# Expert weights issued from ScalarE's queue, time-mix weights scaled by ScalarE, and a decay step moved, in a one-core Perceiver block

## The chip, the core and the metric

The kernel runs on one core of one Trainium2 chip. The metric is the device time of one execution in microseconds; the kernel before took 1017.66 us (median of three executions, 1012.83 to 1019.77). Engine names here are those of the profile: PE is TensorE, ACT is ScalarE, DVE is VectorE, POOL is GpSimd, SP is SyncE. Each engine takes its instructions strictly in the order in which its program was written.

## The reference

One block over 64 sequences of 32 tokens of width 256 (2,048 tokens), in three sublayers with residual sums:

```
x = x + cross_attention(layernorm(x), ctx)       # 1 head, 257 context keys a sequence plus its own, LoRA on q, k, v, o
x = x + rwkv_and_moe(layernorm(x)):
    xn = ln(x); xx = shift(xn)
    xk, xv, xr = xn*mu + xx*(1-mu)               # one mu for each of k, v, r
    k, v, r = xk@Wk, xv@Wv, sigmoid(xr@Wr)
    wkv = running weighted mean of v (max, exp, scan over the 32 tokens)
    x = x + (r*wkv)@Wo
    8 experts, 2 for each token: sigmoid(xr_e@eWr) * (relu(xk_e@eWk)^2 @ eWv)
x = x + geglu_moe(layernorm(x))                  # a shared expert and 1 of 8 for each token
```

All values are float32. The second sublayer's expert weights are eWk (8 x 256 x 512), eWv (8 x 512 x 256) and eWr (8 x 256 x 256), 10 MB in all.

## The kernel before

Tokens are cut into G = 16 chunks of 128. The first block of the kernel is a software pipeline of STEPS = 25 steps, s = 0 to 24, written out by hand; each engine has its own loop over s (`mix_sync`, `mix_pool`, `mix_tensor`, `mix_scalar`, `mix_vector`). In step s chunk s is in attention, chunk s-2 closes its attention, chunks s-3 to s-6 are in the time mix, chunks s-7 to s-9 in the routing for the first experts. From step MOE_AT = 20 on each step also carries one step of the expert pipeline (`moe_tensor`, `moe_scalar`, `moe_vector`, `moe_pool`), which has 39 tiles of 128 rows. After this block come a combine block with the second router, a routing block and the second expert block with 23 tiles; the change does not touch them.

The places that the change and the prediction's steps touch:

- Time-mix weights. `mixed_w[:, i, k, h]` holds Wk, Wv, Wr, each scaled by mu (h = 0) and by 1-mu (h = 1). `mixed_weights(i)` makes four products of 128x256 for one i. POOL does them (L673), i = 0 in step 0, i = 1 and 2 in step 1, behind `time_mix_constants`. The first reader is PE's `keys(0)` in step 4.
- `decay()` is two small ACT instructions in step 0 (L1082, L1084). It waits for the late load `ld_y`; ACT's `hidden(1)` (L1048) and `softmax(0)` (L1066) stand behind it. `time_mix_constants` on POOL waits for its result.
- In the steps' own chain ACT does, among others, `out_T` (L1078), `scaled_in` (L1112), `prob_T` (L1072), `norm_out` (L1098), `exponents` (L1119 to L1129), `query_key` (L1055, L1056), `copy_in` (L1092), `hidden`, `router` (L1144), `softmax`.
- SP's queue carries, in step s: the context keys, `store_normed(g)` (L579, L582) for chunk g = s-7, the expert weights, and in step 19 `moe_pick` (L342 to L344), twelve small table reads into `pick`. `store_normed` is one DMA of 128 rows and four of 31 rows, 1 KB a row. The expert weights go in six DMAs: eWk experts 0 to 5 (3,072 KB, L585) and eWr 0 to 5 (1,536 KB, L594) in step 16; eWk 6, 7 (1,024 KB) and eWv 0 to 4 (2,560 KB, L589) in step 17; eWv 5 to 7 (1,536 KB) and eWr 6, 7 (512 KB) in step 18.
- POOL's `gather(n)` (L358, L360) waits for `pick`. Gathers 0 to 2 stand in POOL's step 19, ahead of `rstd3(13)` (L728 to L732) of step 20.
- PE's `turned(n)` of the expert pipeline is L397, `hidden` L408, `receptance` L423, `down` L436. Its `router(g)` is L912 and L914, `ranks` L978 and L979, `normed_T` L842, `totals()` L984. DVE's `tile_map()` starts at L1353 and waits for `totals()`; it stands ahead of DVE's expert step 4, whose first instruction is L531.

The semaphore waits that order these are the usual ones: a counter of the producer is waited for by the consumer. One is quoted, since the change adds two to PE's side of it:

```
            def keys(n):
                if n == 0:
                    pe.wait_ge(po_mix, 4)
```

Of the kernel before, what the change touches and what calls it, by code (L numbers as in the profile page):

```python
# [5 lines left out]
P = 128  # L6
# [54 lines left out]
def perceiver_block(nc, x_in, ctx_n, ctx_t, w_att, lora, early_in, late_in, w_mix,  # L61
# [22 lines left out]
    with cx, nc.allow_non_contiguous_dma(reason="per-channel vectors, one element a partition"):  # L84
# [182 lines left out]
        def sems1(names):  # L267
# [18 lines left out]
        ac_zin, ac_xn, ac_eb, ac_e, ac_er, ac_z3, ac_zT, ac_lb, ac_lg = sems1(  # L286
            "ac_zin ac_xn ac_eb ac_e ac_er ac_z3 ac_zT ac_lb ac_lg")
# [102 lines left out]
        def moe_tensor(pe):  # L390
# [36 lines left out]
            def down(n):  # L427
                e = pe.value_load(expert1[0:1, n:n + 1], min_val=0, max_val=E - 1)
                if n == 0:
                    pe.wait_ge(dv_ev, G)  # L430
                    pe.wait_ge(ld_moe[3], 16)
                    pe.wait_ge(ld_moe[4], 16)
                pe.wait_ge(m_dsq, n + 1)
                need(pe, m_dy, n)
                for f in range(FKC):
                    last = nc.tensor.matmul(bMY[:, 0:D], hT[:, n % 2, f * P:(f + 1) * P],  # L436
                                            ewv_sb[:, e, f * D:(f + 1) * D], start=f == 0, stop=f == FKC - 1)
                last.then_inc(m_py, 1)
# [11 lines left out]
        def moe_scalar(act):  # L450
            def copies(n):
                if n == 0:
                    act.wait_ge(pe_z, G)
                    act.wait_ge(pe_r, G)
                    act.wait_ge(dv_x1, G)
                    act.wait_ge(ld_moe[2], 16)
                    act.wait_ge(ld_moe[3], 16)
                mapped(act, n)
                act.wait_ge(m_pa, n + 1)
                need(act, m_dx, n - 1)  # L460
                nc.scalar.activation(prevT[:, n % 2], bMT[:, 0:KD * P], ACT.Copy).then_inc(m_ap, 1)
                e = act.value_load(expert1[0:1, n:n + 1], min_val=0, max_val=E - 1)
                need(act, m_ph, n - 1)
                nc.scalar.activation(wk_e[:, n % 2], ewk_sb[:, e], ACT.Copy).then_inc(m_awk, 1)  # L464
# [102 lines left out]
        def mix_sync(sp):  # L567
# [15 lines left out]

            def load_k(lo, hi, i):
                sp.dma_start(ewk_sb[:, lo:hi].rearrange("p e (k f) -> p e k f", k=KD),  # L585
                             eWk[lo:hi].rearrange("e (k p) f -> p e k f", p=P)).then_inc(ld_moe[i], 16)

            def load_v(lo, hi, i):
                sp.dma_start(ewv_sb[:, lo:hi].rearrange("p e (k f) -> p e k f", k=FKC),  # L589
                             eWv[lo:hi].rearrange("e (k p) f -> p e k f", p=P)).then_inc(ld_moe[i], 16)  # L590

            def load_r(lo, hi, i):
                sp.wait_ge(dv_x1, 2 * hi)
                sp.dma_start(ewr_sb[:, lo:hi].rearrange("p e (k f) -> p e k f", k=KD),  # L594
                             eWr[lo:hi].rearrange("e (k p) f -> p e k f", p=P)).then_inc(ld_moe[i], 16)
# [12 lines left out]
            for s in range(STEPS):  # L608
# [5 lines left out]
                if s == 0:  # L614
                    sp.wait_ge(po_mix, 1)
                    sp.dma_start(rows_e.rearrange("(b s) d -> b s d", s=S)[:, 0, 0:D], zero_rows[:]).then_inc(zero_out, 16)
                    sp.dma_start(tab_e.rearrange("(p f) o -> p (f o)", p=P), zero_tab[:]).then_inc(zero_tab_out, 16)
                if g is not None:
                    store_normed(g)
                if s == G:  # L620
                    sp.wait_ge(pe_s, G)
                    load_k(0, 6, 2)
                    load_r(0, 6, 0)
                if s == G + 1:
                    sp.wait_ge(dv_o, G)
                    load_k(6, E, 3)
                    load_v(0, 5, 3)
                if s == G + 2:
                    sp.wait_ge(dv_x1, G)
                    load_v(5, E, 4)  # L630
                    load_r(6, E, 1)
# [11 lines left out]
        def mix_pool(pool):  # L643
# [25 lines left out]

            def mixed_weights(i):  # L670
                for k in range(KD):
                    for h, m in enumerate((mu, one_mu)):
                        last = nc.gpsimd.tensor_scalar(mixed_w[:, i, k, h], mixed_w[:, i, k, 1], m[:, i, k:k + 1],  # L673
                                                       None, ALU.mult)
                last.then_inc(po_mix, 1)
# [87 lines left out]
            for s in range(STEPS):  # L763
# [18 lines left out]
                if s == 0:  # L782
                    time_mix_constants()
                    mixed_weights(0)
                if s == 1:
                    mixed_weights(1)
                    mixed_weights(2)
# [10 lines left out]
        def mix_tensor(pe):  # L798
# [162 lines left out]
            def keys(n):  # L961
                if n == 0:
                    pe.wait_ge(po_mix, 4)
# [27 lines left out]
            for s in range(STEPS):  # L991
# [31 lines left out]
                if s == LAG - 1:  # L1023
                    router_bias()
                if g is not None:
# [3 lines left out]
                if s >= MOE_AT:  # L1029
                    moe(s - MOE_AT)  # L1030
# [3 lines left out]
        def mix_scalar(act):  # L1034
# [8 lines left out]
            nc.scalar.preload_act_table(ACT.Exp)  # L1043

# [35 lines left out]
            def decay():  # L1080
# [3 lines left out]
                nc.scalar.mul(wneg[:], wexp[:], -1.0).then_inc(wneg_done, 1)  # L1084

# [62 lines left out]
            for s in range(STEPS):  # L1148
# [16 lines left out]
                if s == 0:  # L1165
# [7 lines left out]
                if s == LAG - 1:  # L1173
                    router_bias()
                if g is not None:
# [5 lines left out]
                if s >= MOE_AT:  # L1181
                    moe(s - MOE_AT)
# [923 lines left out]
```

## Time and profile before

| what | us |
|---|---|
| median of three executions | 1017.66 (1012.83 to 1019.77) |
| the profiled execution, its own time | 1014.11 |
| span of the profiled execution | 1012.3 |
| PE busy / weight loads | 898.9 / 815.5 |
| DVE, POOL, ACT busy | 424.4, 308.9, 294.3 |
| mean granted clock of PE | 0.948 of 2.4 GHz |

The profiled execution's time lies 1.8 us above its span and 3.6 us below the median. PE is busy for 89% of the span. In the profile's forty slices of 25.3 us PE's busy share is lowest, two and three tenths, in the two slices from 278 to 329 us.

### The profile page before, as it was taken

Reading aid. Unit: us, or ns where it says so; the run is one execution under the profiler, and the core shown is the slowest. Engines: PE = TensorE matmul, PEld = TensorE weight load, DVE = VectorE, ACT = ScalarE, POOL = GpSimd, SP = SyncE. Lnnn points to the kernel's source line nnn. Section 1 sums busy time; section 2 is a strip of 40 time slices with the busy share of each in tenths; the row PEclk is TensorE's granted clock in tenths of the full one; section 3 lists DMA queues with packets and bytes.
Section 4 is the critical chain, followed back from the end, with each engine's and each line's share of the span. In section 5 each row is a group of like instructions: output and inputs, shape, how many; then the busy total and the mean of one; then the engine's idle time right before and its main releaser. Section 6 shows DMA issues by size and latency. Waiting matters only on the chain. (4 is left out here: it accounts for less than half of the span.)

```text
span 1012.3 us, 19824 instructions
## 1 busy us (share of the span) xinstructions
PE 898.9 (89%) x6726; PEld 815.5 (81%) x6726; DVE 424.4 (42%) x1173; ACT 294.3 (29%) x665; POOL 308.9 (31%) x547
## 2 busy tenths in 40 slices
PE   5799999999723898999995999995999999999994
PEld 4577787888722788999984999994899999999993
DVE  2346766767842556555542333336111111111113
ACT  1345555545412444544531111110111111111110
POOL 1823456656515422343203322220210100100006
PEclk8899999999875899999997999997999999999998
DMA  9844545652862232325311111110699898899715
GB/s 349 260 176 163 186 121 173 149 118 38 219 216 55 64 77 67 90 85 182 111 43 58 48 32 32 31 47 11 232 347 324 298 330 317 299 310 328 260 59 166
DMA packets 100417, 163.75 MB, mean 162 GB/s; under 512 B 12488, under 2 KB 78664, under 8 KB 98152
## 3 DMA queue, kind: packets, MB, share of 16 engines
q1 hardware_dynamic: 81392, 115.82, 35.6%
q0 software_dynamic: 7552, 19.56, 7.7%
q10 hardware_dynamic: 11392, 27.34, 7.2%
q8 instruction: 46, 0.75, 0.3%
q14 instruction: 35, 0.29, 0.1%
HBM read 146.08 MB, written 16.60 MB: 161 GB/s over the span
## 5 line engine op out<-in xcount | busy, mean ns | idle before, releaser
L1697 PEld LDWEIGHTS bank<-zT_f,we 128*128 128x128 f32 x1472 | 167.9, 192 | 1.9 <-ACT zT_f L1985 0.7
L1697 PE MATMUL bank<-zT_f,we 128*128 128x128 f32 x1472 | 168.2, 275 | 0.5 <-ACT zT_f L1985 0.5
L1714 DVE TENSOR_TENSOR hT_f<-bank,act_g 128x512 f32<-128x512 f32 x78 | 53.8, 691 | 227.9 <-PE bank L1697 208.2
L1706 ACT ACTIVATE act_g<-bank 128x512 f32<-128x512 f32 x78 | 46.6, 597 | 320.8 <-PE bank L1697 320.8
L1697 PE MATMUL bank<-zT_c,a_x 128*128 128x128 f32 x1024 | 121.3, 280 | 0.3 <-PEq L1527 0.3
L1697 PEld LDWEIGHTS bank<-zT_c,a_x 128*128 128x128 f32 x1024 | 119.1, 196 | 0.8 <-issue 0.7
L863 PE MATMUL bank<-arena_b,mixed_w 128*128 128x128 f32 x768 | 94.2, 281 | 0.0
L863 PEld LDWEIGHTS bank<-arena_b,mixed_w 128*128 128x128 f32 x768 | 91.9, 197 | 1.1 <-issue 0.4
L1721 PE MATMUL bank<-we,hT_f 128*128 128x256 f32 x368 | 83.2, 379 | 0.0
L408 PE MATMUL bank<-arena_b,arena_a 128*128 128x128 f32 x624 | 79.1, 282 | 2.6 <-DVE hT L546 2.6
L408 PEld LDWEIGHTS bank<-arena_b,arena_a 128*128 128x128 f32 x624 | 75.8, 198 | 3.0 <-DVE arena_b L538 3.0
L1721 PEld LDWEIGHTS bank<-we,hT_f 128*128 128x128 f32 x368 | 68.1, 190 | 8.3
L436 PE MATMUL bank<-arena_a,hT 128*128 x312 | 73.8, 379 | 0.7 <-DVE arena_a L552 0.7
L1721 PE MATMUL bank<-mixed_w,hT_f 128*128 128x256 f32 x256 | 61.5, 395 | 5.8 <-DVE hT_f L1714 5.8
L436 PEld LDWEIGHTS bank<-arena_a,hT 128*128 128x128 f32 x312 | 59.2, 190 | 9.1 <-issue 1.1
L1926 POOL COPY pick_f<-table 128x1 uint32 (+1 forms) x23 | 4.3, 186 | 186.3 <-PE bank L1947 159.0
L1721 PEld LDWEIGHTS bank<-mixed_w,hT_f 128*128 128x128 f32 x256 | 49.7, 200 | 13.2 <-DVE hT_f L1714 6.5
L538 DVE SCALAR_TENSOR_TENSOR arena_b<-arena_b,mu_e 128x128 f32<-128x128 f32 x156 | 45.2, 352 | 6.5 <-issue 6.3
L358 POOL COPY mu_e<-late 128x4 f32 x39 | 7.3, 187 | 126.1 <-DVE arena_b L538 101.4
L464 ACT ACTIVATE arena_a<-arena_a 128x1024 f32 x39 | 41.3, 1059 | 10.3 <-issue 10.3
L360 POOL DMA_INDIRECT arena_a<-rows_e,pick x39 | 38.3, 983 | 18.1 <-issue 18.1
L423 PE MATMUL bank<-xz,arena_b 128*128 x156 | 40.7, 384 | 0.0
(279 smaller groups left out, 1304.5 us busy)
## 6 DMA issues: line engine op xcount, KB each, us to landing
we<-in_W_dram SPq DMA_DIRECT2D x69, 1024.0 KB, 7.5
arena_a<-in_ctx_n_dram ACTq DMA_DIRECT2D x16, 1152.0 KB, 8.3
arena_a<-in_ctx_t_dram SPq DMA_DIRECT2D x16, 1028.0 KB, 9.7
rows_y<-arena_a ACTq DMA_DIRECT2D x39, 128.0 KB, 1.7
arena_a<-in_eWk_dram SPq DMA_DIRECT2D x1, 3072.0 KB, 19.8
rows_f<-yr ACTq DMA_DIRECT2D x23, 128.0 KB, 6.1
arena_a<-in_eWv_dram SPq DMA_DIRECT2D x1, 2560.0 KB, 18.7
rows_e<-arena_b SPq DMA_DIRECT2D x16, 128.0 KB
```

The lines of the kernel that those rows point to most:

```text
L358: nc.gpsimd.tensor_copy(mu_e[:, n % NM], cm_mu[:, :, e]).then_inc(m_mu, 1)
L360: nc.gpsimd.indirect_dma_start(out=pair[:, n % NM], out_offset=None, in_=rows, in_offset=bass.IndirectOffsetOnAxis(ap=pick[:, n], axis=0)) ...
L408: last = nc.tensor.matmul(bMH[:, f * P:(f + 1) * P], wk_e[:, n % 2, k * FK + f * P:k * FK + (f + 1) * P], xk[:, n % 2, k * P:(k + 1) * P], ...
L423: last = nc.tensor.matmul(bMR[:, 0:D], xr[:, n % 2, k * P:(k + 1) * P], ewr_sb[:, e, k * D:(k + 1) * D], start=k == 0, stop=k == KD - 1)
L436: last = nc.tensor.matmul(bMY[:, 0:D], hT[:, n % 2, f * P:(f + 1) * P], ewv_sb[:, e, f * D:(f + 1) * D], start=f == 0, stop=f == FKC - 1)
L464: nc.scalar.activation(wk_e[:, n % 2], ewk_sb[:, e], ACT.Copy).then_inc(m_awk, 1)
L538: last = nc.vector.scalar_tensor_tensor(o[:, n % 2, h], diffT[:, n % 2, h], mu_e[:, n % NM, i, k:k + 1], prevT[:, n % 2, h], ALU.mult, ALU ...
L863: last = nc.tensor.matmul(of_seq(bank[:, m * P:(m + 1) * P]), mixed_w[:, i, k, h, m * P:(m + 1) * P], xn[n % 2][:, k, :, 1 - h:1 - h + S], ...
L1697: last = nc.tensor.matmul(bank[half][:, f * P:(f + 1) * P], w12[:, i, k, col0:col0 + P], zT[:, k], start=k == 0, stop=k == KD - 1)
L1706: nc.scalar.activation(act_g[:, half], bU[half][:], ACT.Gelu).then_inc(self.ac_g, 1)
L1714: nc.vector.tensor_tensor(hT[:, parity, half * HH:(half + 1) * HH].rearrange("p f t -> p (f t)"), bG[half][:], act_g[:, half], ALU.mult).t ...
L1721: last = nc.tensor.matmul(bY[parity][:, 0:D], hT[:, parity, f], w3[:, f], start=f == 0, stop=f == HC - 1)
```

## The change

- The six loads of expert weights are issued by ACT in place of SP: eWk 0 to 5 at the end of ACT's step 16; eWk 6, 7, eWv 0 to 4 and eWr 0 to 5 at the end of step 17; eWv 5 to 7 and eWr 6, 7 at the end of step 18. The two loads that share semaphore `ld_moe[3]` (eWk 6, 7 and eWv 0 to 4) are waited for with 32 where it was 16.
- The twelve products of the time-mix weights are done by ACT with `activation(Copy, scale=...)` at the end of step 2, and not by POOL in steps 0 and 1. A new semaphore `ac_mix` tells PE.
- `decay()` and `time_mix_constants` move from step 0 to step 1; SP's two stores of zeros, which wait for the latter, from step 0 to step 2.
- On PE and ACT the expert step stands ahead of `router(g)` in steps 20 to 24 (on PE ahead of `totals()` as well), and no longer behind it.

The diff, cut to its core (the bodies of `load_k`, `load_v` and `load_r` are the same with `act` for `sp`):

```diff
                 if n == 0:
                     pe.wait_ge(dv_ev, G)
-                    pe.wait_ge(ld_moe[3], 16)
+                    pe.wait_ge(ld_moe[3], 32)
                     pe.wait_ge(ld_moe[4], 16)
...
                     act.wait_ge(ld_moe[2], 16)
-                    act.wait_ge(ld_moe[3], 16)
+                    act.wait_ge(ld_moe[3], 32)
...
                 if n < G:
                     load_keys(n)
-                if s == 0:
+                if s == 2:
                     sp.wait_ge(po_mix, 1)
...
                 if g is not None:
                     store_normed(g)
-                if s == G:
-                    sp.wait_ge(pe_s, G)
-                    load_k(0, 6, 2)
-                    load_r(0, 6, 0)
-                if s == G + 1:
-                    sp.wait_ge(dv_o, G)
-                    load_k(6, E, 3)
-                    load_v(0, 5, 3)
-                if s == G + 2:
-                    sp.wait_ge(dv_x1, G)
-                    load_v(5, E, 4)
-                    load_r(6, E, 1)
                 if s == MOE_AT - 1:
                     moe_pick(sp, range(TA))
...
-                if s == 0:
+                if s == 1:
                     time_mix_constants()
-                    mixed_weights(0)
-                if s == 1:
-                    mixed_weights(1)
-                    mixed_weights(2)
                 if s == 2:
                     routing_constants()
...
                 if n == 0:
-                    pe.wait_ge(po_mix, 4)
+                    pe.wait_ge(ac_mix, 3)
+                    pe.wait_ge(po_mix, 1)
                 pe.wait_ge(ac_xn, n + 1)
...
                 if s == LAG - 1:
                     router_bias()
+                if s >= MOE_AT:
+                    moe(s - MOE_AT)
                 if g is not None:
                     router(g)
                 if s == STEPS - 1:
                     totals()
-                if s >= MOE_AT:
-                    moe(s - MOE_AT)
...
+            def mixed_weights(i):
+                act.wait_ge(po_mix, 1)
+                for k in range(KD):
+                    for h, m in enumerate((mu, one_mu)):
+                        last = nc.scalar.activation(mixed_w[:, i, k, h], mixed_w[:, i, k, 1], ACT.Copy, scale=m[:, i, k:k + 1])
+                last.then_inc(ac_mix, 1)
...
-                if s == 0:
+                if s == 1:
                     decay()
...
+                if s >= MOE_AT:
+                    moe(s - MOE_AT)
                 if g is not None:
                     router(g)
                 if a is not None:
                     softmax(a)
                 if N3 <= s + 2 < G:
                     load_values(s + 2)
-                if s >= MOE_AT:
-                    moe(s - MOE_AT)
+                if s == 2:
+                    for i in range(3):
+                        mixed_weights(i)
+                if s == G:
+                    act.wait_ge(pe_s, G)
+                    load_k(0, 6, 2)
+                if s == G + 1:
+                    act.wait_ge(dv_o, G)
+                    load_k(6, E, 3)
+                    load_v(0, 5, 3)
+                    load_r(0, 6, 0)
+                if s == G + 2:
+                    act.wait_ge(dv_x1, G)
+                    load_v(5, E, 4)
+                    load_r(6, E, 1)
```

What this does to the order of instructions, at three places. First ACT at the turn from step 2 to step 3. Before, `softmax(2)` and a load of context values are followed at once by `out_T(1)` (the fourth row) and `scaled_in(0)`:

```order
L1140 ACTIVATE b_row<-bank 1x8 [waits pe_lb]
L1066 ACTIVATE arena_a,ssum<-bank,snm 128x289 [waits dv_o,pe_pt,dv_max]
L1040 DMA arena_a<-in_ctx_n_dram 128x2304 [waits dv_o]
L1078 ACTIVATE arena_a<-bank 128x256 [waits pe_ot]
L1112 ACTIVATE arena_b<-bank,late 128x4x32 [waits pe_z,po_set]
L1112 ACTIVATE arena_b<-bank,late 128x4x32
```

After (softmax is L1044, `out_T` L1056, and the products are L1068; eight more of them stand where the dots are in the program, not shown):

```order
L1044 ACTIVATE arena_a,ssum<-bank,snm 128x289 [waits dv_o,pe_pt,dv_max]
L1005 DMA arena_a<-in_ctx_n_dram 128x2304 [waits dv_o]
L1068 ACTIVATE mixed_w<-mixed_w,late 128x256 [waits po_mix]
L1068 ACTIVATE mixed_w<-mixed_w,one_mu 128x256
...
L1068 ACTIVATE mixed_w<-mixed_w,late 128x256
L1068 ACTIVATE mixed_w<-mixed_w,one_mu 128x256
L1056 ACTIVATE arena_a<-bank 128x256 [waits pe_ot]
```

Twelve ACT instructions now stand between `softmax(2)` and `out_T(1)`.

Second, ACT at the end of step 17: before, `router(10)` (L1144) is followed by `scaled_in(15)` (L1112) and `norm_out(11)` (L1098):

```order
L1134 ACTIVATE arena_b<-bank,r_low 128x256 [waits dv_den2,pe_r]
L1136 ACTIVATE arena_b<-arena_b,r_low 128x256
L1144 ACTIVATE logits<-bank 128x8 [waits pe_l]
L1112 ACTIVATE arena_b<-bank,late 128x4x32 [waits pe_r,pe_z]
L1112 ACTIVATE arena_b<-bank,late 128x4x32
L1098 ACTIVATE arena_b<-a_x,rs 128x256 [waits po_ei,pe_e,po_r3]
```

After (router is L1129, `scaled_in` L1097, `norm_out` L1083):

```order
L1121 ACTIVATE arena_b<-arena_b,r_low 128x256
L1129 ACTIVATE logits<-bank 128x8 [waits pe_l]
L1011 DMA arena_a<-in_eWk_dram 128x4x512 [waits dv_o]
L1015 DMA arena_a<-in_eWv_dram 128x20x256
L1020 DMA xz<-in_eWr_dram 128x12x256 [waits dv_x1]
L1097 ACTIVATE arena_b<-bank,late 128x4x32 [waits pe_r,pe_z]
L1097 ACTIVATE arena_b<-bank,late 128x4x32
L1083 ACTIVATE arena_b<-a_x,rs 128x256 [waits po_ei,pe_e,po_r3]
```

Three loads, 5,120 KB, now stand ahead of `scaled_in(15)`; the same way one stands at the end of step 16 and two at the end of step 18.

Third, PE in step 20. Before, `ranks(12)` and `router(13)` come ahead of the first expert tile's transposes (L397):

```order
L978 MATMUL bank<-mask,before_m 128x8 [waits dv_prod,dv_dk,po_sum,dv_mask]
L979 MATMUL bank<-earlier,ones_m 128x8
L912 MATMUL bank<-b_row,ones_row 128x8 [waits ac_lg,ac_pt,ac_zT,ac_lb]
L914 MATMUL bank<-r_wg,arena_b 128x8 x2
L397 MATMUL bank<-ident,arena_a 128x128 [waits ac_exp,m_got0]
L397 MATMUL bank<-ident,arena_a 128x128 x3
```

After (`ranks` is L943 and L944, `router` L876 and L878):

```order
L943 MATMUL bank<-mask,before_m 128x8 [waits dv_prod,dv_dk,po_sum,dv_mask]
L944 MATMUL bank<-earlier,ones_m 128x8
L397 MATMUL bank<-ident,arena_a 128x128 [waits ac_exp,m_got0]
L397 MATMUL bank<-ident,arena_a 128x128 x3
L876 MATMUL bank<-b_row,ones_row 128x8 [waits ac_lg,ac_pt,ac_zT,ac_lb]
L878 MATMUL bank<-r_wg,arena_b 128x8 x2
```

The transposes have moved ahead of the router; in step 24 `totals()` has likewise moved behind a whole expert step of 18 matmuls and transposes.

## Rows read from the trace of the kernel before

**Rows 1.** Busy time by stretch: us of the stretch, each engine, granted clock, DMA share, GB/s.

```profile
80.00:240.00 160.00, 155.41 (x1407) 130.25 (x1405) 112.48 (x321) 84.39 (x243) 87.06 (x163) 1.00 0.49 136
...
300.00:304.00 4.00, 0.00 (x0) 0.00 (x0) 0.00 (x0) 0.00 (x0) 0.00 (x0) 0.50 0.08 24
```

**Rows 2.** Who waited for whom from 240 to 370: us in total, times, longest.

```profile
PE bank L842 <- ACT arena_b L1098: 35.3, 4, 28.3
ACT arena_b L1098 <- POOL rs L732: 32.4, 3, 28.3
```

**Rows 3.** Timeline of POOL at the gap: start us, us, what, [idle before <-releaser].

```profile
308.13 0.18 POOL L358 COPY mu_e<-late 128x4 f32 x1 [24.62 <-DMA pick<-tab_e]
```

**Rows 4.** Timeline of SP's queue, 247 to 315: start us, us to issue.

```profile
247.15 1.53 SPq L582 DMA_DIRECT2D rows_e<-arena_b  x4
248.73 0.40 SPq L585 DMA_DIRECT2D arena_a<-in_eWk_dram  x1
249.18 7.57 SPq L594 DMA_DIRECT2D xz<-in_eWr_dram  x1
...
271.64 1.27 SPq L585 DMA_DIRECT2D arena_a<-in_eWk_dram  x1
...
276.85 7.79 SPq L579 DMA_DIRECT2D rows_e<-arena_b  x1
...
296.36 5.00 SPq L582 DMA_DIRECT2D rows_e<-arena_b  x4
302.46 12.53 SPq L344 DMA_DIRECT2D pick<-tab_e  x12
```

**Rows 5.** Timeline of ACT, 252 to 281.

```profile
252.83 0.16 ACT L1144 ACTIVATE logits<-bank 128x8 f32<-128x8 f32 x1
...
265.19 0.80 ACT L1112 ACTIVATE arena_b<-bank,late 128x128 f32<-128x128 f32 x2
...
268.94 0.42 ACT L1119 ACTIVATE arena_b<-arena_b 128x256 f32<-128x256 f32 x1 [2.47 <-DVE arena_b L1246]
...
280.51 0.42 ACT L1119 ACTIVATE arena_b<-arena_b 128x256 f32<-128x256 f32 x1 [3.17 <-DVE arena_b L1246]
```

**Rows 6.** Timeline of ACT in the first steps.

```profile
26.41 0.20 ACT L1082 ACTIVATE wexp<-late 128x2 f32<-128x2 f32 x1 [6.62 <-DMA t_wo<-in_w_mix_dram]
...
27.06 0.50 ACT L1066 ACTIVATE arena_a<-bank,snm 128x289 f32<-128x289 f32 x1
...
46.56 0.51 ACT L1092 ACTIVATE arena_b<-a_x,rs 128x256 f32<-128x256 f32 x1 [4.32 <-issue]
...
46.98 0.36 ACT L1048 ACTIVATE arena_a<-bank 128x256 f32<-128x256 f32 x1
...
47.89 0.38 ACT L1078 ACTIVATE arena_a<-bank 128x256 f32<-128x256 f32 x1
```

**Rows 7.** Timelines of DVE and POOL in the first steps.

```profile
25.70 0.15 DVE L1210 TENSOR_SCALAR snm<-smx 128x1 f32<-128x1 f32 x1
...
43.04 0.18 DVE L1232 BATCH_NORM_AGGREGATE mv<-st 128x2 f32<-128x6 f32 x1
...
44.02 0.30 POOL L710 TENSOR_SCALAR rs<-mv 128x1 f32<-128x1 f32 x1
```

**Rows 8.** Timeline of PE: the same sixteen matmuls in step 3 and in step 4.

```profile
49.17 3.41 PE L854 MATMUL bank<-arena_a 128*128 128x128 f32 x16
...
61.20 2.05 PE L854 MATMUL bank<-arena_a 128*128 128x128 f32 x16
```

**Rows 9.** Timelines of PE and DVE in steps 20 to 24.

```profile
315.81 0.56 PE L912 MATMUL bank<-b_row,ones_row 1*128 1x8 f32 x2 [0.49 <-issue]
...
317.18 1.09 PE L397 MATMUL bank<-ident,arena_a 128*128 128x128 f32 x4
...
349.55 0.17 PE L984 MATMUL bank<-earlier,ones_m 128*128 128x8 bf16 x1
...
354.01 0.42 DVE L531 TENSOR_TENSOR arena_b<-bank,arena_b 128x256 f32<-128x256 f32 x1
```

More of the change, by code:

```diff
@@ L285, in perceiver_block @@
             "pe_z pe_k pe_vv pe_r pe_x pe_e pe_l pe_lb pe_rank pe_tot")
-        ac_zin, ac_xn, ac_eb, ac_e, ac_er, ac_z3, ac_zT, ac_lb, ac_lg = sems1(
-            "ac_zin ac_xn ac_eb ac_e ac_er ac_z3 ac_zT ac_lb ac_lg")
+        ac_mix, ac_zin, ac_xn, ac_eb, ac_e, ac_er, ac_z3, ac_zT, ac_lb, ac_lg = sems1(
+            "ac_mix ac_zin ac_xn ac_eb ac_e ac_er ac_z3 ac_zT ac_lb ac_lg")
         dv_dk, dv_aa, dv_ev, dv_den2, dv_rw, dv_x2, dv_mv, dv_mask, dv_prod, dv_slot, dv_map = sems1(
@@ L582, in store_normed @@
                     sp.dma_start(rows_e[r + 1:r + S, 0:D], ei[j * S:j * S + S - 1, n % EI]).then_inc(ei_out[n % EI], 16)
[L584 to L595, printed above, removed]
             load_x(0)
@@ L668, in time_mix_constants @@
                 nc.gpsimd.memset(w_tab[:].rearrange("p k (j s) -> p (k j) s", s=S)[:, :, S - 1:S], NEG).then_inc(po_mix, 1)
[L670 to L675, printed above, removed]
             def routing_constants():
@@ L1043, in mix_scalar, with load_k, load_v, load_r @@
             nc.scalar.preload_act_table(ACT.Exp)
+            def load_k(lo, hi, i):
+                act.dma_start(ewk_sb[:, lo:hi].rearrange("p e (k f) -> p e k f", k=KD),
+                             eWk[lo:hi].rearrange("e (k p) f -> p e k f", p=P)).then_inc(ld_moe[i], 16)
+            def load_v(lo, hi, i):
+                act.dma_start(ewv_sb[:, lo:hi].rearrange("p e (k f) -> p e k f", k=FKC),
+                             eWv[lo:hi].rearrange("e (k p) f -> p e k f", p=P)).then_inc(ld_moe[i], 16)
+            def load_r(lo, hi, i):
+                act.wait_ge(dv_x1, 2 * hi)
+                act.dma_start(ewr_sb[:, lo:hi].rearrange("p e (k f) -> p e k f", k=KD),
+                             eWr[lo:hi].rearrange("e (k p) f -> p e k f", p=P)).then_inc(ld_moe[i], 16)
             def hidden(n):
```

## The prediction

> **What bounds the kernel now.** I read the busy times by stretch first. From 80 to 240 us PE works 155.4 of 160 us at the full clock [rows 1]; the steps of the attention pipeline are bound by PE there, so what the start loses or wins is carried on to the end of the stretch and nothing absorbs it. From 300 to 304 us PE does nothing, at the lower clock of 1.2 GHz, and the DMA engines are 0.08 busy at 24 GB/s [rows 1]: neither compute nor bandwidth is the limit there.
>
> The waits of 240 to 370 us name the chain. PE's `normed_T` waited for ACT's `norm_out`, once for 28.3 us; `norm_out` waited as long for POOL's `rstd3` [rows 2]. POOL had no wait of its own for `rstd3`: it stood behind `gather(0)`, which waited 24.62 us, from 283.5 to 308.13, for `pick` [rows 3]. The pick is issued by SP, and SP's queue shows why it came late: chunk 12's rows were ready at 283.5, but SP was still issuing chunk 11's stores and expert weights; chunk 12's last four stores were issued from 296.36 to 301.36 and the first pick at 302.46 [rows 4]. Issuing costs little when the queue is empty (four stores in 1.53 us, 3,072 KB in 0.40) and much behind a large load (7.57 us, 7.79 us) [rows 4].
>
> So there are two places: a start, where ACT, POOL and DVE hand work to PE in small steps, and the gap before the first expert tile.
>
> **The start, step 0 to step 3.** `decay()` held ACT until 26.41 waiting for a load, and `softmax(0)` started at 27.06 [rows 6], though its maximum was ready at 25.85 [rows 7]. With decay later it starts at 25.9: 1.1 us won on the chain. POOL's twelve products (0.9 us each) held `rstd1(0)` until 44.02, while DVE had its input ready at 43.22 [rows 7]: 0.8 us. A slower DVE instruction beside POOL's work I put at another 0.4. Sum 2.3 us won before ACT's `softmax(2)`.
>
> ACT then has twelve products of 128x256. The nearest row is `copy_in`, the same shape with a scale from memory: 0.51 us, the next instruction starting 0.42 us later [rows 6]. Twelve times 0.42 is 5.0 us. Nothing hides them: before, `out_T(1)` began at 47.89 right behind `softmax(2)` [rows 6], and PE's next transposes, and behind them all of its step 3, wait for `out_T(1)`. Net loss 5.0 - 2.3 = 2.7 us. PE idles longer than before there. Its sixteen matmuls of step 3 took 3.41 us where those of step 4, at 2.4 GHz, took 2.05 [rows 8]; a longer stretch at 1.2 GHz costs perhaps 0.6 more. **Start: +3.3 us**, between +1 (half of the products covered) and +6.
>
> **The gap, if ACT lost nothing.** Without weights in SP's queue chunk 12's stores are issued at 283.5 in 1.9 us (0.4 + 1.53) [rows 4], the first table read follows 1.1 us later as before (301.36 to 302.46) [rows 4], and takes the 5.7 us of before, from 302.46 to 308.13 [rows 3, 4]: `gather(0)` at 292.2, 16 us earlier.
>
> **What ACT loses.** A load issued by ACT holds everything behind it on ACT. The step 16 load costs 0.4, and ACT has slack there. In step 17 ACT issues eWk 6, 7, eWv 0 to 4 and eWr at 265.3 (where `scaled_in(15)` stood, 265.19 [rows 5]). Lower bound 1.2 us, three times 0.4. Upper bound: before, from the issue of the same first two until whatever stood third was issued, SP spent 13.0 us (271.64 to 276.85 + 7.79 = 284.64) [rows 4]. There the queue also held chunk 10's four stores of 31 rows; ACT's does not. I take 8. Of these 2.4 fall into ACT's wait for DVE, 2.47 us ahead of `exponents(14)` [rows 5]: 5.6 us late. Behind ACT wait PE's `normed_T`, `ranks`, the time-mix matmuls, then DVE, POOL and chunk 12's rows: all 5.6 late. In step 18 two more loads cost 0.8 to 5; I take 1, within ACT's next wait of 3.17 us [rows 5]. The weights land well before tile 0: issued between 253 and 283. **Gap: -16 + 5.6 = -10.4 us**; with both lower bounds about -15, with both upper bounds -16 + 10.6 + 1.8 = -3.6.
>
> One rule of the Trainium skill bears on the four stores of 31 rows. From 300 to 304 us the DMA engines were 0.08 busy [rows 1], little more than one sixteenth, while these stores were in the queue. "DMA: Bandwidth & Descriptors", section "Why a DMA increments its semaphore by 16 and not by 1", says that a DMA is spread over the largest number of engines up to 16 that divides its slowest dimension on both sides; 31 rows would go to one engine. By that rule one engine remains a meeting place of stores and weights whichever queue they come from, and the sum would lie nearer to -3.6 than to -15; the trace agrees as far as the 0.08 goes.
>
> **Expert step ahead of the router, steps 20 to 24.** Before, tile 0's transposes stood behind the router's matmuls, 315.81 against 317.18 [rows 9]. Moving them ahead brings the expert step, and POOL's next gather behind it, up to 1.9 us forward in each of steps 20 to 22 (the router's four matmuls and the wait for its input; ACT's copy moves likewise); the chain then runs through `router(15)` behind the expert step, so about 3.3 us are left by step 23. Step 24 gives them back: `totals()`, at 349.55 [rows 9], moves behind an expert step of about 5.0 us, and DVE's `tile_map`, which ended as its expert step began at 354.01 [rows 9], now holds that step. PE's next tile comes 4.1 us later against it. Net **+0.8 us**, between -3 and +3.
>
> **The sum.** +3.3 - 10.4 + 0.8 = -6.3 us. The profiled execution's own time of 1014.1 becomes 1007.8. It lay 3.6 us below the median; from the median 1017.7 the same sum gives **1011.4 us**. The stores of zeros and the routing constants are cost at nothing: SP has no other work between its key loads, and their readers come steps later. A measurement of this kernel can tell about 1% (10 us) from no change.
>
> **The rivals.**
> - *ACT's queue never fills.* For: 3,072 KB went out in 0.40 us. Against: 7.79 us behind 2,560 KB [rows 4]. Then the gap shrinks by 15: 3.3 - 15 + 0.8 = -11, 1007 us. Chance 0.2.
> - *ACT is held as SP was.* The upper bounds: 3.3 - 3.6 + 0.8 = +0.5, 1018 us. For: these are the same transfers. Chance 0.2.
> - *The transfers bound the gap, not their issue.* The pick lands when one DMA engine has worked off its share, from either queue; the gap stays, and the start's loss remains: +4.1, 1022 us. For: the 0.08 of rows 1, and the pick's 5.7 us. Against: 24.6 us of waiting while SP issued. Sentence by itself: the Trainium skill, "DMA: Bandwidth & Descriptors", section "Issuing engines are not separate DMA queues", says that issuing from several engines saves only the issue time, usually small; by it the saving would be near none, but the rows show issue times of 5 to 8 us. Chance 0.1.
> - *Slower.* ACT is held the full 13.0 us in step 17, before that 7.6 behind the step 16 load, and SP's stores still take 6 us as they meet weights on the same engine (5.00 for four against 1.53 [rows 4]). Loss 10.6 + 1.8 + 7.6 + 4.4 = 24.4 against a gain of 16: +8.4 + 4.1 = +12.5, 1030 us. It decides once ACT's and SP's losses pass 22 us; even is at 11.9. Chance 0.1.
>
> My forecast has 0.4. Its own range, from the bounds, is 1006 to 1017. Down to the first rival and up to the third, with some room for the spread of executions: 1004 to 1023. Faster by over 1% (below 1007.5): half and more of the first rival, a part of mine, 0.22. Slower by over 1% (above 1027.8): 0.07. Within 1%: 0.71.
>
> **What would show it.** In the changed profile: `softmax(0)` at 25.9; twelve ACT products of 0.42 in a row and `out_T(1)` near 50.5; PE's step 4 about 3 us later. On ACT's queue the third load of step 17 issuing for about 7 us. On SP four stores in 1.5 to 2 us and the first pick near 295 (before: 302.5) after allowing for the start's shift; POOL's wait for it down from 24.6 to some 10 us. A gap of PE, on its 28 us of before, of 17 to 19. PE idle after step 24 for about 4 us. It is wrong if issuing on ACT holds ACT for more than 12 us in all, if the pick still lands near 308, or if the ACT products are hidden.

## The result, and the profile after

The changed kernel takes 1024.79 us (median of seven executions, 1022.08 to 1028.73), the kernel before 1017.66 (1012.83 to 1020.08) in the same session: 1.0083 times as long, 95% interval 1.0057 to 1.0109. It is slower by 0.8%, where 6.3 us less were forecast. The time lies above the range (1004 to 1023). The profiled execution has its own time of 1024.79 and a span of 1022.7, against 1014.11 and 1012.3: 10.4 us of span to explain, some 3 of them because the profiled execution of before was a quick one.

**The start** came out as worked out. The timeline of ACT, changed kernel (start us, us, what):

```profile
25.82 0.50 ACT L1044 ACTIVATE arena_a<-bank,snm 128x289 f32<-128x289 f32 x1 [2.46 <-DVE snm L1210]
...
44.50 0.51 ACT L1077 ACTIVATE arena_b<-a_x,rs 128x256 f32<-128x256 f32 x1 [3.50 <-DVE a_x L1236]
...
45.89 0.49 ACT L1068 ACTIVATE mixed_w<-mixed_w,late 128x256 f32<-128x256 f32 x1
...
50.27 0.50 ACT L1068 ACTIVATE mixed_w<-mixed_w,one_mu 128x256 f32<-128x256 f32 x1
50.67 0.36 ACT L1056 ACTIVATE arena_a<-bank 128x256 f32<-128x256 f32 x1
```

`softmax(0)` starts at 25.82 (forecast 25.9), `copy_in(0)` at 44.50, 2.1 us before that of [rows 6] (2.3 forecast), the twelve products fill 4.8 us (5.0), and `out_T(1)` is 2.8 us late. PE idles 5.39 us for it, 0.56 before, and does its sixteen matmuls of step 3 (timeline of PE) more slowly than in [rows 8] (3.41):

```profile
52.46 3.78 PE L818 MATMUL bank<-arena_a 128*128 128x128 f32 x16
```

**The gap** did not shrink. Timelines of SP's queue, of ACT with its queue, and of POOL:

```profile
250.81 0.35 SPq L579 DMA_DIRECT2D rows_e<-arena_b  x1
251.20 1.52 SPq L582 DMA_DIRECT2D rows_e<-arena_b  x4
...
297.33 0.34 SPq L579 DMA_DIRECT2D rows_e<-arena_b  x1
297.71 5.47 SPq L582 DMA_DIRECT2D rows_e<-arena_b  x4
304.29 13.67 SPq L344 DMA_DIRECT2D pick<-tab_e  x12
```

```profile
268.81 0.38 ACTq L1011 DMA_DIRECT2D arena_a<-in_eWk_dram  x1
...
269.21 0.60 ACTq L1015 DMA_DIRECT2D arena_a<-in_eWv_dram  x1
269.85 11.46 ACTq L1020 DMA_DIRECT2D xz<-in_eWr_dram  x1
281.42 0.81 ACT L1097 ACTIVATE arena_b<-bank,late 128x128 f32<-128x128 f32 x2 [12.09 <-issue]
...
290.96 4.18 ACTq L1020 DMA_DIRECT2D xz<-in_eWr_dram  x1
295.27 0.60 ACT L1083 ACTIVATE arena_b<-a_x,rs 128x256 f32<-128x256 f32 x1 [4.47 <-issue]
```

```profile
312.33 0.18 POOL L358 COPY mu_e<-late 128x4 f32 x1 [14.87 <-DMA pick<-tab_e]
```

Reading them against [rows 3 to 5]: chunk 9's four stores are 4.05 us later than in [rows 4] (251.20 against 247.15), so the start's loss, 3.7 at the end of those sixteen matmuls, arrives whole. These four took 1.52 us with nothing else in the DMA engines. ACT is then held 12.09 us in step 17 and 4.47 in step 18. Chunk 12's rows come to SP at 297.33. POOL's wait for the pick has fallen from 24.62 to 14.87 us as hoped, but `gather(0)` is at 312.33 against 308.13: 4.2 us late, which is what the start made it, and nothing is won. From chunk 12's rows to the first pick SP now takes 6.96 us where it took 19.0 (283.5 to 302.46): 12.0 us won. Against it, the rows are ready 9.8 us later than the start alone makes them, behind ACT's hold, and the pick takes 8.04 us in place of 5.67 from its issue to `gather(0)`, 2.4 us more. SP won 12.0 us; ACT and the pick lost 12.2.

Behind that hold PE stood idle for 13.08 us (timeline of PE), and the stretch table (columns as in [rows 1]) has its clock at 0.50, that is at 1.2 GHz:

```profile
282.76 0.69 PE L806 MATMUL bank<-ident,arena_b 128*128 128x128 f32 x2 [13.08 <-ACT arena_b L1083]
```

```profile
272.00:288.00 16.00, 5.24 (x27) 5.18 (x28) 7.38 (x27) 3.99 (x11) 4.80 (x8) 0.50 1.06 283
```

**Steps 20 to 24.** Timeline of PE of the changed kernel, and then the same place of the kernel before:

```profile
349.90 0.60 PE L397 MATMUL bank<-ident,arena_a 128*128 128x128 f32 x4
...
354.72 0.17 PE L949 MATMUL bank<-earlier,ones_m 128*128 128x8 bf16 x1
358.97 0.63 PE L397 MATMUL bank<-ident,arena_a 128*128 128x128 f32 x4 [4.08 <-DVE arena_b L531]
360.87 3.75 PE L408 MATMUL bank<-arena_b,arena_a 128*128 128x128 f32 x16 [1.27 <-DVE hT L546]
364.42 1.91 PE L423 MATMUL bank<-xz,arena_b 128*128 x4
366.12 2.35 PE L436 MATMUL bank<-arena_a,hT 128*128 x8
368.31 0.60 PE L397 MATMUL bank<-ident,arena_a 128*128 128x128 f32 x4
```

```profile
349.57 0.63 PE L397 MATMUL bank<-ident,arena_a 128*128 128x128 f32 x4
...
354.58 0.63 PE L397 MATMUL bank<-ident,arena_a 128*128 128x128 f32 x4
356.48 2.02 PE L408 MATMUL bank<-arena_b,arena_a 128*128 128x128 f32 x16 [1.27 <-DVE hT L546]
358.34 1.03 PE L423 MATMUL bank<-xz,arena_b 128*128 x4
359.20 1.89 PE L436 MATMUL bank<-arena_a,hT 128*128 x8
360.93 0.60 PE L397 MATMUL bank<-ident,arena_a 128*128 128x128 f32 x4
```

Tile 4's transposes start at 349.90 against 349.57: the 4.2 us behind have been won back to 0.3. Then `totals()` (L949) comes at 354.72, PE idles 4.08 us for DVE as foreseen, and what was not foreseen: the matmuls of this tile, 28 of them, run at the lower clock, 3.75, 1.91 and 2.35 us in place of 2.02, 1.03 and 1.89, 3.1 us more. The clock did not fall in the 4.08 us themselves: it is 1.00 from 359 to 360, where the four transposes take 0.63 us as before, and 0.50 from 361 on, behind the 1.27 us of waiting that both kernels have. Tile 6 is 7.4 us late.

The rest of the 10.4: 1.7 us at tile 14, where PE idles the same short times in both kernels (1.28 us in the rows below) and the same sixteen matmuls take 2.89 us in one and 2.02 in the other (0.9 us, the rest in the matmuls behind them); and 1.3 us spread over the blocks behind, where the program is the same.

```profile
410.47 2.89 PE L408 MATMUL bank<-arena_b,arena_a 128*128 128x128 f32 x16 [1.28 <-DVE hT L546]
```

```profile
403.08 2.02 PE L408 MATMUL bank<-arena_b,arena_a 128*128 128x128 f32 x16 [1.28 <-DVE hT L546]
```

### The profile page after: what moved, and what is told of

Same layout as the page of the kernel before. It is cut to its first block and busy times, and to the rows that moved or that the text cites. A ratio compares the mean times of both kernels' runs of the same rounds, so it can differ in the third digit from the quotient of the medians.

```text
span 1022.7 us, 19824 instructions
## 1 busy us (share of the span) xinstructions
PE 908.0 (89%) x6726; PEld 823.2 (80%) x6726; DVE 425.9 (42%) x1173; ACT 298.4 (29%) x677; POOL 297.9 (29%) x535
## 5 line engine op out<-in xcount | busy, mean ns | idle before, releaser
L827 PE MATMUL bank<-arena_b,mixed_w 128*128 128x128 f32 x768 | 96.6, 285 | 0.0
L827 PEld LDWEIGHTS bank<-arena_b,mixed_w 128*128 128x128 f32 x768 | 94.3, 201 | 1.1 <-issue 0.4
L408 PE MATMUL bank<-arena_b,arena_a 128*128 128x128 f32 x624 | 81.9, 288 | 2.6 <-DVE hT L546 2.6
L408 PEld LDWEIGHTS bank<-arena_b,arena_a 128*128 128x128 f32 x624 | 78.4, 204 | 3.0 <-DVE arena_b L538 3.0
L464 ACT ACTIVATE arena_a<-arena_a 128x1024 f32 x39 | 41.3, 1058 | 10.4 <-issue 10.4
```

What stands on the lines that cost most here:

```text
L408: last = nc.tensor.matmul(bMH[:, f * P:(f + 1) * P], wk_e[:, n % 2, k * FK + f * P:k * FK + (f + 1) * P], xk[:, n % 2, k * P:(k + 1) * P], ...
L827: last = nc.tensor.matmul(of_seq(bank[:, m * P:(m + 1) * P]), mixed_w[:, i, k, h, m * P:(m + 1) * P], xn[n % 2][:, k, :, 1 - h:1 - h + S], ...
```

## The experiments

Ratios are to the kernel before, run in the same session on the same chip; comparing two of them carries about 0.35 points of uncertainty (0.1 point is 1 us). Compare ratios and not medians: the kernel before had medians from 1014.65 to 1017.66 us in the five sessions. "It" is the changed kernel.

| kernel | median us | ratio | 95% interval |
|---|---|---|---|
| changed kernel | 1024.79 | 1.0083 | 1.0057 to 1.0109 |
| it, order undone | 1023.83 | 1.0055 | 1.0027 to 1.0084 |
| it, totals() ahead | 1019.85 | 1.0015 | 0.9988 to 1.0042 |
| it, start undone | 1022.46 | 1.0036 | 1.0005 to 1.0068 |
| it, queue undone | 1025.88 | 1.0084 | 1.0054 to 1.0115 |
| it, late loads | 1017.94 | 1.0030 | 1.0009 to 1.0051 |
| it, products covered | 1017.38 | 1.0021 | 1.0000 to 1.0041 |
| it, split stores | 1013.32 | 0.9980 | 0.9959 to 1.0001 |
| it, split stores, queue undone | 1015.49 | 1.0005 | 0.9985 to 1.0024 |
| late loads, totals() ahead, start undone | 1005.47 | 0.9903 | 0.9866 to 0.9940 |
| the same with split stores | 998.56 | 0.9848 | 0.9817 to 0.9878 |
| all of it, products covered | 999.53 | 0.9854 | 0.9827 to 0.9881 |
| before, split stores | 1008.85 | 0.9941 | 0.9913 to 0.9968 |
| before, reorder without totals() | 1010.63 | 0.9948 | 0.9926 to 0.9970 |
| before, both of these | 1006.01 | 0.9916 | 0.9886 to 0.9945 |
| before, decay() later | 1017.12 | 1.0023 | 1.0002 to 1.0045 |

### One part undone at a time

Queue undone puts the six loads back into `mix_sync` as before; start undone puts the products back on POOL and `decay()` into step 0.

> The changed kernel with the six expert weight loads on SP's queue in steps 16 to 18 as before; start and reorder stay changed. Theory A (the move of the queue won nothing, since what SP gained ACT lost): within 2 us of the changed kernel; gather(0) again about 312, POOL's wait for the pick 24 us in place of 15, ACT not held. Theory B (the move won 10 us as forecast and something else lost more): 10 us more, 1035. Theory C (the move is itself a loss, by the half clock behind ACT's hold): 2 to 4 us less.

> The changed kernel with the start as before: time-mix weights by POOL in steps 0 and 1, decay() and time_mix_constants() in step 0. Theory A (the start costs 3.5 to 4 us and nothing absorbs it): 4 us less, 1021, with step 4 of PE and everything behind it 4 us earlier. Theory B (part of it is swallowed at the gap, since the pick is bound by what SP's and ACT's queues still hold): 0 to 2 us less.

Queue undone: 1.0084 against 1.0083. Theory A holds and B's 10 us are ruled out; C's 2 to 4 us lie at the edge of what the comparison can tell. The largest part of the change is worth nothing that can be measured. `gather(0)` comes at the same time, with a wait of 24.59 us in place of 14.87:

```profile
312.39 0.18 POOL L358 COPY mu_e<-late 128x4 f32 x1 [24.59 <-DMA pick<-tab_e]
```

That the two agree to 0.06 us is chance: in the two other kernels below that have this start and these loads on ACT (order undone, `totals()` ahead) ACT was held 17.06 and 16.07 us and `gather(0)` came at 316.76 and 316.56.

Start undone: 0.47 points less, 4.8 us, nearest to theory A's 4; the uncertainty of 3.5 us just reaches B's 2.

```diff
-                if s >= MOE_AT:
-                    moe(s - MOE_AT)
                 if g is not None:
                     router(g)
                 if s == STEPS - 1:
                     totals()
+                if s >= MOE_AT:
+                    moe(s - MOE_AT)
```

> The changed kernel with the expert step of steps 20 to 24 behind router() and totals() again, on PE and ACT. Theory A (the reorder costs about 7 us net: 3.9 won by step 23, then PE idle for 4 us behind totals() and the next matmuls at 1.2 GHz): about 7 us less than the changed kernel, 1018, and in the trace no idle PE behind step 24. Theory B (the prediction's size, +0.8 net): 1 us less, 1024. Theory C (what is lost there is absorbed later by the pipeline of tiles): within 1 us of the changed kernel although the idle time is gone.

> The changed kernel with totals() alone put ahead of the expert step of step 24 on PE; the rest of the reorder stays. Theory A (totals() is the one bad place, the rest of the reorder wins 3.9 us): 7 to 11 us less than the changed kernel, 1014 to 1018, no idle stretch of PE before the next tile's hidden matmuls. Theory B (prediction): 4 us less, 1021. Theory C (absorbed later): within 1 us.

Order undone (the diff above, likewise on ACT) gives 0.28 points, 2.8 us, which does not tell the theories apart. Theory A's 7 us also left out the 3.9 that it names itself: 7.1 lost (from 0.3 us late at tile 4 to 7.4 at tile 6) less 3.9 won is 3.2, and the 2.8 fit that. By the trace PE's idle time is gone, but in this execution `gather(0)` was 4.4 us later. `totals()` alone put ahead gives 0.68 points, 6.9 us, at the edge of theory A and above B's 4, which the uncertainty does not exclude. Its trace agrees: `gather(0)` 4.2 us later than in the changed kernel, tile 6 2.6 us earlier. PE has no idle time before tile 5 (first row) and the full clock behind it:

```profile
359.37 0.63 PE L397 MATMUL bank<-ident,arena_a 128*128 128x128 f32 x4
361.27 2.02 PE L408 MATMUL bank<-arena_b,arena_a 128*128 128x128 f32 x16 [1.27 <-DVE hT L546]
```

So three places, each known to some 3.5 us: start 4.8, `totals()` 6.9, queue 0. With the 5.3 us that the forward half of the reorder wins (below), the parts add up to 4.8 + 6.9 - 5.3 = 6.4 us, against the 8.4 of 0.83 points, which is within that uncertainty.

### Why the queue's move won nothing

Late loads: what held ACT is issued where ACT waits anyway.

```diff
                     load_v(0, 5, 3)
-                    load_r(0, 6, 0)
-                if s == G + 2:
+                if s == G + 3:
                     act.wait_ge(dv_x1, G)
                     load_v(5, E, 4)
+                    load_r(0, 6, 0)
                     load_r(6, E, 1)
```

> The changed kernel with the loads that hold ACT moved: eWr 0 to 5, eWv 5 to 7 and eWr 6, 7 all issued at the end of ACT's step 19, where ACT waits for the gap anyway; step 17 keeps eWk 6, 7 and eWv 0 to 4. Theory A (the gap's 16 us were lost to ACT being held 12 to 16 us in step 17 and 4 in step 18): ACT held under 1.5 us in step 17, chunk 12's stores near 288, first pick near 291, gather(0) near 297 in place of 312, about 1010 us. Theory B (what the queues already hold on one DMA engine sets when the pick lands): ACT is not held, but the four 31-row stores take 5 us or more and the pick lands 8 us or more after its issue, gather(0) at 300 to 305, 1013 to 1018. Theory C (the transfers as a whole bound the first tiles): the gap shorter, but the first tiles wait for weights until 330 or later, 1020 or more.

0.53 points, 5.4 us, where A had 15. ACT is held 2.17 us only and chunk 12's rows come at 286.89, 10.4 us earlier. But SP and the pick now take most of what ACT gave back (theory B, and `gather(0)` still later than its 300 to 305): four stores 8.24 us, and 11.0 us from the pick's issue to `gather(0)`:

```profile
286.89 0.34 SPq L579 DMA_DIRECT2D rows_e<-arena_b  x1
287.27 8.24 SPq L582 DMA_DIRECT2D rows_e<-arena_b  x4
296.63 13.59 SPq L344 DMA_DIRECT2D pick<-tab_e  x12
```

```profile
307.67 0.18 POOL L358 COPY mu_e<-late 128x4 f32 x1 [20.64 <-DMA pick<-tab_e]
```

> The late loads above, totals() ahead of the expert step of step 24 (the rest of the reorder kept), and the start as before. Theory A: the three add up from the changed kernel's 1024.8: 15 for the gap, 6.8 for totals(), 4.7 for the start, so about 998. Theory B: 1003. Theory C: 1012 or more.

1005.47, nearest to B's 1003. The three gains measured one by one, 0.53 + 0.68 + 0.47 points, would give a ratio of 0.9915; it is 0.9903.

Split stores test the stores themselves: the same data in eight stores a chunk in place of four (`OUT_PER`, the count that is waited for, follows):

```diff
-                    sp.dma_start(rows_e[r + 1:r + S, 0:D], ei[j * S:j * S + S - 1, n % EI]).then_inc(ei_out[n % EI], 16)
+                    sp.dma_start(rows_e[r + 1:r + 17, 0:D], ei[j * S:j * S + 16, n % EI]).then_inc(ei_out[n % EI], 16)
+                    sp.dma_start(rows_e[r + 17:r + S, 0:D], ei[j * S + 16:j * S + S - 1, n % EI]).then_inc(ei_out[n % EI], 16)
```

> The changed kernel with each 31-row store split in one of 16 and one of 15 rows (eight small stores a chunk in place of four). Theory A (31 rows all go through one DMA engine, 16 and 15 are spread): each issue keeps near 0.4 us even behind large loads, so the eight take 3 to 4 us in all in place of 4 to 7.3, ACT's hold in step 17 falls by some us since that one engine no longer lags, and the pick lands within 6 us: 2 to 6 us less than the changed kernel. Theory B (the issue is slow because the queues are full as a whole, however the rows are cut): eight stores take twice as long as four, 8 to 12 us, and the kernel is 3 to 6 us slower.

> The kernel before with the same split of the 31-row stores. Theory A: SP's stores and the loads behind them are issued sooner (4 stores took 5 to 5.9 us in steps 17 to 19), first pick before 300 in place of 302.5, 2 to 8 us less than before, near 1010. Theory B: eight stores take 10 us each step, pick later, 5 to 15 us more.

Theory A: 1.03 points, 10.4 us, on the changed kernel, where it had 2 to 6, and 0.59 points, 6.0 us, on the kernel before, within its 2 to 8. Twice as many stores, with the weights still in the queues, take less time than four did. SP, ACT and POOL of the changed kernel with split stores (L582 now stores 16 rows, L583 15):

```profile
292.68 0.43 SPq L582 DMA_DIRECT2D rows_e<-arena_b  x1
...
295.82 0.43 SPq L583 DMA_DIRECT2D rows_e<-arena_b  x1
297.35 12.90 SPq L344 DMA_DIRECT2D pick<-tab_e  x12
```

```profile
268.51 7.64 ACTq L1021 DMA_DIRECT2D xz<-in_eWr_dram  x1
276.25 0.81 ACT L1098 ACTIVATE arena_b<-bank,late 128x128 f32<-128x128 f32 x2 [8.20 <-issue]
```

```profile
302.65 0.18 POOL L358 COPY mu_e<-late 128x4 f32 x1 [10.23 <-DMA pick<-tab_e]
```

Eight stores in 3.6 us against 5.47 for four; ACT held 8.20 us against 12.09 in step 17 (in step 18 5.93 against 4.47); 5.3 us from the pick's issue to `gather(0)` against 8.0. `gather(0)` is 9.7 us earlier: 5.0 by the rows, 1.9 by the stores, 2.7 by the pick. The volume, the queue and the place of every load are those of the changed kernel; only the rows in a store, and so the number of stores, differ. The Trainium skill, "DMA: Bandwidth & Descriptors", section "Why a DMA increments its semaphore by 16 and not by 1", gives the count of engines as the largest number up to 16 that divides the slowest dimension on both sides: 1 for 31 rows, 16 and 15 for the halves. The 10.4 us agree with it.

The DMA engines show the one engine at work. Stretches of the changed kernel up to `gather(0)` at 312.33, when the weights' rate is gone, and then of the one with split stores (columns as in [rows 1]):

```profile
304.00:308.00 4.00, 0.85 (x4) 0.39 (x3) 3.39 (x12) 0.18 (x2) 0.00 (x0) 1.00 0.09 24
308.00:312.00 4.00, 0.00 (x0) 0.00 (x0) 1.53 (x2) 0.00 (x0) 0.00 (x0) 0.63 0.12 22
```

```profile
300.00:304.00 4.00, 0.00 (x0) 0.00 (x0) 3.01 (x6) 0.00 (x0) 0.81 (x2) 0.63 0.07 6
```

From 300 to 312 us the changed kernel moves 22 to 24 GB/s, one sixteenth of the 370 that the engines move together at full load (286 to 288 us), and some 270 KB in all, about what the eight 31-row stores of chunks 11 and 12 hold (248 KB). With split stores this tail is gone. So before the split one engine carried 124 KB of stores a chunk beside its share of the weights, and the pick landed when it was through. That ACT's issue of the weights and SP's next store also waited for that one engine is read from their times falling with the split (12.09 to 8.20 us in step 17, 5.47 to 3.6) and is not seen directly; 8.20 us of hold remain with the rows spread, beside engines at full load.

> The changed kernel with the split stores (1013.3 us) and the weights back on SP's queue. Theory A (with rows spread over the DMA engines nothing in SP's queue is slow any more, and the queue's move is worth nothing or costs what ACT is held, 8.2 and 5.9 us): 1009 to 1013. Theory B (weights in SP's queue still delay the stores and the pick by more than ACT's hold costs): 1016 to 1022.

1.0005 against 0.9980: 2.5 us, between the theories and no more than the uncertainty of a comparison. By the trace `gather(0)` stands at 302.84, with the loads on ACT at 302.65.

> All that the runs so far speak for: ACT issues the weights, but those that held it only at the end of step 19; stores of 16 and 15 rows; totals() ahead of the expert step of step 24; the start as before. With the stores of 31 rows this stood at 1005.5, four of them taking 8.23 us and the pick 11.0 us to land. Theory A (one DMA engine carried stores, pick and its share of the weights): the eight stores of chunk 12 take 4 us and the pick 5 us, so gather(0) near 293 in place of 302.5, 996 us. Theory B (8 us and more lie in the weights as a whole, 6.6 MB still in the queues): gather(0) stays at 300 or later, 1003 or more.

998.56 us, ratio 0.9848: the best version, 1.5% faster than before and 2.3% faster than the changed kernel. It is nearest to theory A, whose 996 is missed by 2.6 us in the median; the profiled execution's own time is 997.74. The eight stores take 5.1 us (283.99 to 289.09) where four took 8.23, and `gather(0)` is at 296.31, between A's 293 and B's 300. The last of the stores, the pick, and POOL:

```profile
287.19 1.90 SPq L583 DMA_DIRECT2D rows_e<-arena_b  x1
290.20 12.93 SPq L344 DMA_DIRECT2D pick<-tab_e  x12
```

```profile
296.31 0.18 POOL L358 COPY mu_e<-late 128x4 f32 x1 [12.56 <-DMA pick<-tab_e]
```

> The kernel before with the split stores and the reorder without totals(): the 998.6 us version but for the queue and time of the weight loads. Theory A (the queue's move with the late loads is worth what the trace of that version shows, the pick issued at 290.2 in place of 298.7 and gather(0) at 296.3 in place of 302.3): 5 to 7 us more, 1004 to 1006. Theory B (only the split mattered, later weights cost elsewhere): within 2 us of 998.6.

1006.01, ratio 0.9916, 0.68 points above 0.9848: theory A. Once the stores are split, issuing the loads from ACT, three of them late where ACT waits, is worth some 7 us. Queue and time changed together here: late loads on SP's own queue were not tried, so how much of the 7 us is the queue's is not shown.

### The reorder and the start on their own

> The kernel before with one edit: the expert step ahead of router() on PE and ACT in steps 20 to 24, totals() staying ahead of it. Theory A (the forward half of the reorder wins 3 to 4 us by step 23 and nothing takes it back): 3 to 4 us less than before, 1012. Theory B (the next stage absorbs it, or a clock drop eats it): within 1 us.

The kernel before with the reorder, `totals()` staying ahead: 0.52 points less, 5.3 us (3.0 to 7.5), theory A. The forward half of the reorder is real.

> The kernel before with one edit: decay(), time_mix_constants() and the stores of zeros one or two steps later, the twelve products staying on POOL (four in step 1, eight in step 2). Theory A (the prediction's): softmax(0) starts at 25.9 in place of 27.06, so 1.1 us won there, but POOL's products, 3.6 us in step 1 and 7.2 in step 2, now stand ahead of rstd0 and rstd1 of steps 2 and 3 and cost 0 to 6 us: step 4 of PE between 57.3 and 63. Theory B (PE catches up what ACT loses in step 0): PE's step 4 unchanged but for POOL.

Slower by 0.23 points (0.02 to 0.45), as theory A allows: PE's `keys(0)` of step 4 (L863) starts at 61.36, within its 57.3 to 63, against 58.69 before. `softmax(0)` is at 25.98, 1.1 us earlier as worked out, but ACT then waits 7.53 us for POOL's `routing_constants` (L697), which the products of step 2 push back:

```profile
53.45 0.81 ACT L1112 ACTIVATE arena_b<-bank,late 128x128 f32<-128x128 f32 x2 [7.53 <-POOL arena_b L697]
```

Its profiled execution (1023.89 us) is the slowest of its twelve, so its later stages are not read.

The last two kernels keep the changed start but put the twelve products ahead of `copy_in` in steps 2 and 3:

```diff
+                if s == 2:
+                    mixed_weights(0)
+                    mixed_weights(1)
+                if s == 3:
+                    mixed_weights(2)
                 if live(s - LAG + 1) is not None:
                     copy_in(s - LAG + 1)
...
-                if s == 2:
-                    for i in range(3):
-                        mixed_weights(i)
```

> The changed kernel with the twelve products moved from the end of ACT's step 2 into ACT's waits ahead of copy_in: eight in step 2 (ACT waits 3.50 us there, they take 3.2), four in step 3 (3.66 us, they take 1.6). Theory A (only the place costs): out_T(1) at 45.9 in place of 50.67, PE's step 4 about 5 us earlier than in the changed kernel and 2 earlier than before, 1019 to 1020 us. Theory B (ACT's products slow or delay something else, or the chain at the start runs elsewhere): less than 2 us won.

> The 998.6 us version with the changed start and the products covered, in place of the start as before. Theory A: 1 to 2.5 us less, 996 to 997.5. Theory B: no gain or a loss, 998.5 to 1001.

The same twelve products, in ACT's waits, on the changed kernel: 0.62 points less than it, 6.3 us, theory A (5). `out_T(1)` (L1056) starts at 44.91 against 50.67, and 47.89 in [rows 6]:

```profile
43.52 0.51 ACT L1077 ACTIVATE arena_b<-a_x,rs 128x256 f32<-128x256 f32 x1 [0.32 <-issue]
...
44.91 0.37 ACT L1056 ACTIVATE arena_a<-bank 128x256 f32<-128x256 f32 x1
```

On the best version it gives nothing that can be measured (0.9854 against 0.9848), theory B by the times, though its one profiled execution was 1.8 us quicker, with the stages up to the gap 4.6 us earlier. Where that goes in the other executions stays open.

## Why the prediction was wrong

**Start: right.** +3.3 forecast; 3.5 us at the last matmuls of step 3 and 4.05 at chunk 9 in the trace, 4.8 when undone. Both the gains (2.1 for 2.3) and the products (4.8 for 5.0) are as worked out, and "nothing hides them" holds at the place where they were put.

**The gap: wrong, and this is what turned the sign.** The line was -16 + 5.6 = -10.4; it came out +0.2 (gather 4.2 late, of which 4.05 brought along). Against the forecast, shifted by the start, three of its steps fell short:

- "I take 8" for ACT's hold in step 17, with a loss of 5.6 behind it: ACT was held 12.09 us and another 4.47 in step 18 where I took 1, with PE at 1.2 GHz behind it. Chunk 12's rows came 9.8 us late (297.33 against 283.5 + 4.05) in place of 5.6: 4.2 us. In three other kernels with the same loads the hold was 15.6 to 17.1 us, above the 13.0 that I had as upper bound, and in a fourth 11.97. The reason for taking less than the bound, that ACT's queue does not hold 31-row stores, did not help: with those stores split on SP's queue the hold fell from 12.09 to 8.20 us. What makes it vary by 5 us between kernels with the same loads is open.
- "in 1.9 us (0.4 + 1.53)" and 1.1 for chunk 12's stores up to the first pick: 6.96 us, 4.0 more. The 1.53 was read where SP's queue was empty and the DMA engines as well. At the gap only the queue was empty.
- "takes the 5.7 us of before" for the pick: 8.04 us, 2.3 more; one DMA engine was still working off 31-row stores.

The sum of the three, 10.5, is the gain that did not come. In outcome this is the third rival, "the transfers bound the gap, not their issue" (chance 0.1): the gap stays, 1022 us. In its parts it is the second rival's hold of ACT (rows 9.8 us late, where it had 12.4) with the fourth's slow stores (4.0 us more, where it had 4.4). The issue did count for something: with ACT no longer held (late loads) `gather(0)` came 4.7 us earlier. I had the rule that names the one engine beside the sum, and priced the sum as if the queue alone mattered. The range did not cover it: with every upper bound, +6 - 3.6 + 3, the sum gives 1023.1 us, and none of these bounds holds a slower store or a slower pick. That the third rival's 1022 us lies 2.8 us below the measured time is partly luck, since it has nothing of the lower clock of the next step.

**Expert step ahead of the router: half right.** The forward part is confirmed: 3.9 us by tile 4 for 3.3, and 5.3 us (3.0 to 7.5) on the kernel before. The giving back was "PE's next tile comes 4.1 us later": the idle time was 4.08, but the step left out what the clock does after it, 3.1 us. +0.8 became +3.2 by the trace, and `totals()` put ahead gives 6.9 us back. In the start I had priced that very effect; here I had not.

**The sum.** Trace: 4.05 + 0.15 + 3.2 (from 4.2 late at the gather to 7.4 at tile 6) + 1.7 + 1.3 = 10.4. The medians differ by 7.1 us. The lower clock at tile 14 and the last 1.3 us are not traced to the change; the first came in nine of the seventeen profiled executions and not in the other eight.

## What to carry to other kernels

Read the issue time of a DMA at a moment when the DMA engines are as loaded as they will be at the place in question: the same four stores took 1.53 us with idle engines and 5.5 to 8.2 beside weights. If a queue is slow, look at the shape of what is in it before moving it to another engine: four stores of 31 rows a chunk, a number that nothing up to 16 but 1 divides, held up two queues here, and cutting each into 16 and 15 rows did more (10.4 us) than moving 10 MB of loads to another queue (0). And put work that an engine must do into one of its waits: the same twelve instructions delayed the chain by 4.8 us at the end of a step, and inside ACT's waits by nothing that the trace shows.

## What the runs showed of the hardware that I had not expected

- One load's issue held ACT for 10.89 to 15.51 us in the five kernels that have it in step 17 with 31-row stores, with the two loads ahead of it issued in 0.4 to 2.4 us. A wait of this kind is charged to "issue" in the profile, with no semaphore named.
- Stores of 31 rows leave a tail of 22 to 24 GB/s, one sixteenth of the full rate of 370; stores of 16 and 15 rows leave none.
- PE's clock after a short idle time: 4.08 us idle, four transposes at the full clock and another 1.27 us idle were followed by matmuls at 1.2 GHz (granted clock 0.53 in the stretch below), 3.1 us lost. At tile 14 the same short idle times (1.55 and 1.28 us) were followed by 2.89 to 3.75 us for sixteen matmuls in nine profiled executions and by 2.02 in eight; which it is was not traced to anything in the program.

```profile
360.00:364.00 4.00, 3.13 (x15) 3.16 (x16) 2.53 (x8) 1.08 (x2) 1.81 (x4) 0.53 0.27 66
```
